# Attention projections on four column tiles, constants built on VectorE, edge scratch moved out of the weight ring

## The chip, the cores and the metric

One core of a Trainium2 chip. The metric is the device time of one launch in microseconds (us). The kernel before: median 733.49 us of 3 runs (733.29 to 733.63).

Engine names are those of the profile: PE is TensorE's matmul, PEld its weight load, DVE VectorE, ACT ScalarE, POOL GpSimd, SP SyncE, whose queue issues the weight transfers.

## The reference

Everything is float32, with N = 96 nodes and D = 1024 features.

```python
# graph attention, 16 heads of 64
h = layernorm(x)
q = h @ wq.T + bq;   k = h @ wk.T + bk;   v = h @ wv.T + bv
q2 = heads(q @ wiq.T + biq); k2 = heads(k @ wik.T + bik); v2 = heads(v @ wiv.T + biv)
mask = full((96, 96), -inf); mask[src, dst] = softplus(etw)[edge_type - 1]   # 3168 edges, the last writer wins
attn = softmax(q2 @ k2.T / 8 + mask)
x = x + (merge(attn @ v2) @ wo.T + bo)
# mixture of experts: 8 experts, each 1024 -> 4096 -> 1024, top 2 of 8 per node
h = layernorm(x)
gates = softmax(top2(h @ gate_w.T))
x = x + sum_e combine[:, e] * (relu(h @ w1[e].T) @ w2[e].T)
```

The seven attention matrices are 4 MB each, the expert matrices 268 MB together, and every weight is used once.

## The kernel before

**Weights.** All weights pass through a ring in SBUF of slots of 128 x 2048 floats (1.05 MB, a "chunk"). SP issues the transfers strictly in program order on one queue: 28 attention chunks (four for each of Q, K, Q2, K2, V, V2, O, in this order), then the expert chunks in pairs of 2 MB. `gslot(g)` places attention chunk g in 20 slots (`GSLOTS`); the first expert also uses two late slots inside `heads`, once the attention has read it (`pv_done`). A slot is reused when `gnn_used` (attention chunks used) or `chunk_used` (expert chunks used) says so; SP waits there, and everything behind waits with it. After the first expert the ring is 16 slots. `AGAIN` counts how many slots that first round leaves to the second expert.

**Edge scratch.** The edge list is turned into the mask on the chip: one-hot matrices of source and destination (`src1h`, `dst1h`), a matrix `same` that finds duplicate edges, and `map_groups`, 33 matmuls in 7 groups that put the codes into a 96 x 96 map. These arrays lie in ring slots 8 to 11 (`early`), the raw rows in slots 6 and 7. SP therefore waits for `rows_ready` before it fills slot 6, and for `map_done` (all 7 groups) before it fills slot 8, which is attention chunk 16.

**Projections.** Q, K, Q2, K2 and V are made transposed (`project_T`): the weight chunk is the stationary operand, in tiles of 128 x 128, and the 96 tokens move; 64 + 64 matmuls give eight column blocks, which ACT copies out with the bias (`proj_read`). V2 and O are made in rows (`project`): the tokens are stationary, 256 weight columns move. PE's order is written by hand: the cell groups of the edge work (rows broadcast by matmul, compared on DVE) lie between the four Q chunks, the map groups around the first Q2 chunk. Then K2, V, the scores, V2, the transposes of the probabilities, `attn @ v2`, O.

**Around it.** POOL builds the constants (identity, triangle, iotas) before PE can begin its first transposes. DVE makes the layer norm, the edge comparisons, the map's maximum and mask, the softmax (ACT has the exponentials) and the sums; after O come the second layer norm, the gate, the routing (`rank`, `count`, job table), and then the expert stage: for each job and half of the hidden size (`unit`), 8 chunks of w1 and 8 of w2, each used by four matmuls on four column tiles (32 tokens stationary, 512 columns moving, lines 827 and 856).

The lines of the wait in question, in SP's program:

```python
if gslot(g) == 6:
    sp_.wait_ge(rows_ready, 1)
if gslot(g) == 8:
    sp_.wait_ge(map_done, NG)
if g >= GSLOTS:
    sp_.wait_ge(gnn_used, g - GSLOTS + 1)
sp_.dma_start(slot(gslot(g)), gnn_w_d[g]).then_inc(gnn_in[g], 16)
```

Of the kernel before, what the change touches and what calls it, by code (L numbers as in the profile page):

```python
# [23 lines left out]
F16 = mybir.dt.float16  # L24
# [5 lines left out]
P = 128  # L30
# [22 lines left out]
EXTRA = 4  # L53
LATE = 2
GSLOTS = RING + EXTRA
SLOTS_ALL = GSLOTS + LATE
# [7 lines left out]
assert UF == 4 * HALF and CT * 4 * P == UF and W1C == KT and W2C == 2 * CT and W1C % 2 == CT % 2 == GSLOTS % 2 == LATE % 2 == AGAIN % 2 == 0 and 0 < AGAIN <= RING  # L64
# [4 lines left out]
CW = D // GC  # L69
NGC = 7 * GC  # L70
assert NG // 2 + 1 == GC


def gslot(g):

    return (g - (NGC - GSLOTS)) % GSLOTS
# [7 lines left out]
def gnn_moe_kernel(nc, x_d, rows_d, cols_d, etw_d, gnn_w_d, colb_d, biv_d, bo_d, gate_d, w1_d, w2_d, out_d):  # L84
    with ExitStack() as ctx:
# [7 lines left out]
        ring = sb("ring", [P, GSLOTS * CHUNK])  # L93

        heads = sb("heads", [P, 3 * HEADS * N])
        assert 3 * HEADS * N >= LATE * CHUNK and 2 * KT * N == HEADS * N

        def slot(s, n=1):
            if s >= GSLOTS:
                return heads[:, (s - GSLOTS) * CHUNK:(s - GSLOTS + n) * CHUNK]  # L100
# [7 lines left out]
        src1h = early[0:N, 2 * EDGES:3 * EDGES].rearrange("p (t j) -> p t j", j=N)  # L108
        dst1h = early[0:N, 3 * EDGES:4 * EDGES].rearrange("p (t j) -> p t j", j=N)
# [5 lines left out]
        qvT_s = sb("qvT", [P, KT * N])  # L115
        koT_s = sb("koT", [P, KT * N])
        qk2T, attn, attnT = (heads[:, i * HEADS * N:(i + 1) * HEADS * N] for i in range(3))
        xT, qvT, koT, q2T, k2T = (t.rearrange("p (k n) -> p k n", n=N) for t in (
            xT_s[:, :], qvT_s[:, :], koT_s[:, :], qk2T[:, 0:KT * N], qk2T[:, KT * N:]))
# [4 lines left out]
        bo_row, biv_row = attn[0:1, 0:D], attnT[0:1, 384:384 + D]  # L124
# [17 lines left out]
        iota_i = sb("iota_i", [N, N], I32)  # L142
        iota_f = sb("iota_f", [N, N])
        iota16 = sb("iota16", [N, N], F16)
        code_i = sb("code_i", [N, EC], I32)
# [7 lines left out]
        merged, mtmp = attnT[0:N, 0:N], attnT[0:N, N:2 * N]  # L153
        mcode_i = attnT[0:N, 2 * N:3 * N].bitcast(I32)
# [3 lines left out]
        colb = sb("colb", [P, 5, KT])  # L158
# [35 lines left out]
        def gathered(b, n):  # L194
# [6 lines left out]
        x_in, rows_in, cols_in, etw_in, colb_in, gate_in, biv_in, bo_in = (  # L201
            sem(s) for s in ("x_in", "rows_in", "cols_in", "etw_in", "colb_in", "gate_in", "biv_in", "bo_in"))
        gnn_in = [sem(f"gnn_in{g}") for g in range(NGC)]
# [11 lines left out]
        bo_ready, biv_ready = sem("bo_ready"), sem("biv_ready")  # L215
# [7 lines left out]
        proj_read = sem("proj_read")  # L223
# [78 lines left out]
        def _(pool):  # L302
            pool.dma_start(cols_i[:, :, :], cols_d).then_inc(cols_in, 16)
            pool.memset(ones[:, :], 1.0).then_inc(pool_step, 1)
            pool.memset(ident[:, :], 1.0).then_inc(pool_step, 1)
            pool.memset(pair16[:, :], 1.0).then_inc(pool_step, 1)
            pool.iota(iota_i[:, :], [[1, N]], base=0, channel_multiplier=0).then_inc(pool_step, 1)
            pool.iota(code_i[:, :], [[SHIFT, EC]], base=0, channel_multiplier=0).then_inc(pool_step, 1)
            pool.wait_ge(pool_step, 5)

            pool.affine_select(out=ident[:, :], in_=ident[:, :], compare_op=ALU.is_equal, fill=0.0, base=0,
                               pattern=[[1, P]], channel_multiplier=-1).then_inc(const_ready, 1)

            pool.affine_select(out=upper[:, :], in_=ones[:, :], compare_op=ALU.is_gt, fill=0.0, base=0,
                               pattern=[[1, N]], channel_multiplier=-1).then_inc(const_ready, 1)
            pool.memset(pair16[0:1, :], float(N)).then_inc(const_ready, 1)
            pool.tensor_copy(iota_f[:, :], iota_i[:, :]).then_inc(const_ready, 1)
            pool.tensor_copy(iota16[:, :], iota_i[:, :]).then_inc(const_ready, 1)
            pool.wait_ge(const_ready, 5)
            pool.tensor_copy(tri16[:, :], upper[:, :]).then_inc(const_ready, 1)  # L320

            pool.iota(lower_i[:, :, :], [[1, E], [-1, E]], base=0, channel_multiplier=0).then_inc(const_ready, 1)
# [3 lines left out]
            pool.wait_ge(biv_in, 16)  # L326
            pool.wait_ge(xT_done, 2)
            pool.partition_broadcast(xn[:, :], biv_row, N).then_inc(biv_ready, 1)
# [3 lines left out]
        def _(act):  # L332
# [5 lines left out]
            act.dma_start(biv_row, biv_d).then_inc(biv_in, 16)  # L338
# [9 lines left out]
            for b in range(2):  # L348
                act.wait_ge(xT_done, b + 1)
                nc.scalar.copy(xT[:, 4 * b:4 * b + 4, :], quarter(bank[b])).then_inc(xT_ready, 1)  # L350
# [6 lines left out]
            banks = {Q: (2, 3), K: (4, 5), Q2: (6, 7), K2: (2, 3), V: (4, 5)}  # L357
            outs = {Q: qvT, K: koT, Q2: q2T, V: qvT, K2: k2T}
            for m in (Q, K, Q2, K2, V):
                for h in range(2):  # L360
                    act.wait_ge(gnn_used, GC * m + 2 * h + 2)
                    for t in range(4 * h, 4 * h + 4):
                        c = P * (t % 4)
                        last = nc.scalar.activation(outs[m][:, t, :], bank[banks[m][t // 4]][:, c:c + N],
                                                    ACT.Identity, bias=colb[:, m, t:t + 1])
                    last.then_inc(proj_read, 1)
# [4 lines left out]
            act.wait_ge(biv_ready, 1)  # L371
            for b in range(4):
                act.wait_ge(probsT_done, b + 1)
                nc.scalar.copy(probsT[:, 4 * b:4 * b + 4, :], quarter(bank[(0, 1, 6, 7)[b]], N)).then_inc(probsT_ready, 1)
            for b in range(2):
                act.wait_ge(pv_done, b + 1)
                nc.scalar.copy(koT[:, 4 * b:4 * b + 4, :], quarter(bank[4 + b])).then_inc(oT_ready, 1)  # L377
            nc.scalar.activation(warm[:, :], warm[:, :], ACT.Sqrt).then_inc(act_step, 1)
            root(2)
# [23 lines left out]
        def _(dve):  # L403
# [26 lines left out]
            nc.vector.memset(warm[:, :], 1.0).then_inc(warm_ready, 1)  # L430
            dve.wait_ge(x_in, 16)
# [20 lines left out]
            dve.wait_ge(const_ready, 8)  # L452
# [6 lines left out]
            step(nc.vector.tensor_copy(t8, code_i[:, :]))  # L459
            steps_done()  # L460
            step(tt(cls, cls, cols[:, 2, :], ALU.add))
            for one_hot, end in ((dst1h, 1), (src1h, 0)):
                step(tt(one_hot, iota16[:, None, :].to_broadcast([N, EC, N]),
                        cols16[:, end, :, None].to_broadcast([N, EC, N]), ALU.is_equal))
            for g in range(NG):
                a, n = g * EG, min(EG, EC - g * EG)
                dve.wait_ge(cell_done, g + 1)
                ins = tt(same[:, a:a + n, :], edge_bank(bank[g % 2], n),
                         cell[:, a:a + n, None].to_broadcast([N, n, N]), ALU.is_equal)
                ins.then_inc(same_done, 1)  # L470
# [16 lines left out]
            for g in range(NG):  # L487
                n = min(EG, EC - g * EG)
                dve.wait_ge(map_done, g + 1)
                nc.vector.tensor_reduce(mtmp if g else merged, edge_bank(bank[g % 4], n).rearrange("p t j -> p j t"),  # L490
# [24 lines left out]
            for b in range(4):  # L515
                s = probs[:, 4 * b:4 * b + 4, :]
                dve.wait_ge(score_done, b + 1)
                step(stt(s, quarter(bank[(0, 1, 6, 7)[b]], N), SCALE, mask[:, None, :].to_broadcast([N, 4, N]),
# [13 lines left out]
            dve.wait_ge(biv_ready, 1)  # L532
            for h in range(2):
                dve.wait_ge(gnn_used, GC * V2 + 2 * h + 2)
                half = slice(h * HALF, (h + 1) * HALF)
                tt(v2[:, half], bank[2 + h][0:N, :], xn[:, half], ALU.add).then_inc(v2_ready, 1)

            step(nc.vector.tensor_copy(kk[:, :, :], iota_f[:, 0:OVER, None].to_broadcast([N, OVER, E])))  # L540
            step(nc.vector.tensor_single_scalar(lower_i[:, :, :], lower_i[:, :, :], 0, ALU.is_gt))
            step(nc.vector.memset(rt[:, 9, 0:1], 0.0))
            for h in range(2):
                dve.wait_ge(gnn_used, GC * O + 2 * h + 2)
# [383 lines left out]
```

## Time and profile before

| | before |
|---|---|
| median of 3 runs | 733.49 us |
| the profiled execution, its own time | 732.87 us |
| its span | 731.1 us |
| busy PE, PEld, DVE, ACT, POOL | 499.5, 206.6, 92.2, 47.7, 5.9 us |
| moved by DMA | 298.95 MB, mean 409 GB/s over the span |
| mean granted clock of PE | 0.875 |

The span runs from the first to the last instruction of the profiled execution; the time of that execution is 1.77 us longer. Busy time is given per engine, and engines work side by side, so the columns don't add up to the span. The granted clock is TensorE's, as a share of 2.4 GHz; 0.50 is 1.2 GHz. "<-" names what an engine waited for.

### The profile page before, as it was taken

Reading aid. Unit: us, or ns where it says so; the run is one execution under the profiler, and the core shown is the slowest. Engines: PE = TensorE matmul, PEld = TensorE weight load, DVE = VectorE, ACT = ScalarE, POOL = GpSimd, SP = SyncE. Lnnn points to the kernel's source line nnn. Section 1 sums busy time; section 2 is a strip of 40 time slices with the busy share of each in tenths; the row PEclk is TensorE's granted clock in tenths of the full one; section 3 lists DMA queues with packets and bytes.
Section 4 is the critical chain, followed back from the end, with each engine's and each line's share of the span. In section 5 each row is a group of like instructions: output and inputs, shape, how many; then the busy total and the mean of one; then the engine's idle time right before and its main releaser. Section 6 shows DMA issues by size and latency. Waiting matters only on the chain.

```text
span 731.1 us, 7598 instructions
## 1 busy us (share of the span) xinstructions
PE 499.5 (68%) x3266; PEld 206.6 (28%) x3266; DVE 92.2 (13%) x220; ACT 47.7 (7%) x108; POOL 5.9 (1%) x20
## 2 busy tenths in 40 slices
PE   0999999789665756656666557655556566665665
PEld 0999987423111311121112111211112111211121
DVE  3473061520000000000000000000000000000000
ACT  1211122100000000000000000000000000000000
POOL 1100000000000000000000000000000000000000
PEclk9999999899978778797788887998989987988798
DMA  8948999899999999999999999999999999999995
GB/s 336 421 191 325 425 427 429 352 388 413 428 429 427 429 430 429 427 427 427 428 430 430 430 427 428 428 427 429 430 430 430 427 427 428 427 429 430 430 430 222
DMA packets 23256, 298.95 MB, mean 409 GB/s; under 512 B 2964, under 2 KB 2964, under 8 KB 3270
## 3 DMA queue, kind: packets, MB, share of 16 engines
q1 hardware_dynamic: 22800, 298.59, 96.6%
q8 instruction: 12, 0.20, 0.1%
q10 hardware_dynamic: 408, 0.09, 0.1%
q0 software_dynamic: 32, 0.04, 0.0%
q14 instruction: 4, 0.03, 0.0%
HBM read 298.32 MB, written 0.39 MB: 409 GB/s over the span
## 4 chain that ended last, share of the span: by engine, by line
DMA 69%; PE 27%; issue 2%; DVE 1%; POOL 0%; ACT 0%; DVEq 0%; SPq 0%; POOLq 0%
DMA ring<-in_w 69%; PE bank L701 10%; PE bank L856 7%; PE bank L712 4%; PE bank L827 2%; PE bank L847 1%; PE bank L810 1%; PE bank L720 0%; PE bank L765 0%; PE bank L783 0%; PE bank L746 0%; PE bank L799 0%; PE bank L732 0%; DVE x_s L676 0%; PE bank L773 0%
## 5 line engine op out<-in xcount | busy, mean ns | idle before, releaser
L827 PE MATMUL bank<-ring,xT 128*32 128x512 f32 x1008 | 158.7, 764 | 100.4 <-DMA ring<-in_w 100.0
L856 PE MATMUL bank<-ring,koT 128*32 128x512 f32 x1024 | 149.7, 714 | 82.9 <-DMA ring<-in_w 76.5
L827 PEld LDWEIGHTS bank<-ring,xT 128*32 128x32 f32 x1008 | 31.3, 128 | 222.7 <-DMA ring<-in_w 158.5
L856 PEld LDWEIGHTS bank<-ring,koT 128*32 128x32 f32 x1024 | 30.0, 118 | 182.3 <-DMA ring<-in_w 120.9
L847 PE MATMUL bank<-x_s,sc 128*96 128x512 f32 x64 | 41.2, 730 | 12.9 <-DVE x_s L676 12.9
L701 PE MATMUL bank<-xT,ring 128*128 128x96 f32 x384 | 46.8, 285 | 0.6 <-ACT xT L350 0.6
L665 DVE COPY koT<-bank 128x512 f32<-128x512 f32 x16 | 11.1, 691 | 283.0 <-PE bank L835 283.0
L701 PEld LDWEIGHTS bank<-xT,ring 128*128 128x128 f32 x384 | 45.9, 201 | 2.1 <-issue 1.1
L676 DVE COPY x_s<-bank 128x512 f32<-128x512 f32 x16 | 11.1, 692 | 239.6 <-PE bank L856 239.6
L392 ACT ACTIVATE qvT<-bank 128x512 f32<-128x512 f32 x16 | 9.6, 597 | 414.0 <-PE bank L827 414.0
L847 PEld LDWEIGHTS bank<-x_s,sc 128*96 128x96 f32 x64 | 9.2, 188 | 50.8 <-DVE x_s L676 31.6
L810 PE MATMUL bank<-xT,xn 96*128 96x96 f32 x144 | 20.5, 304 | 0.6 <-DVE xT L583 0.6
L810 PEld LDWEIGHTS bank<-xT,xn 96*128 96x128 f32 x144 | 19.6, 219 | 0.7 <-DVE xT L583 0.7
L835 PE MATMUL bank<-ident,qvT 128*128 128x128 f32 x64 | 11.0, 296 | 11.1 <-ACT qvT L392 11.1
L397 ACT COPY x_s<-bank 128x512 f32<-128x512 f32 x16 | 9.4, 586 | 114.5 <-PE bank L856 114.5
L835 PEld LDWEIGHTS bank<-ident,qvT 128*128 128x128 f32 x64 | 7.0, 145 | 30.2 <-ACT qvT L392 30.2
L701 PE MATMUL bank<-qvT,ring 128*128 128x96 f32 x128 | 14.7, 276 | 0.0
L701 PE MATMUL bank<-koT,ring 128*128 128x96 f32 x128 | 14.5, 275 | 0.0
L701 PEld LDWEIGHTS bank<-qvT,ring 128*128 128x128 f32 x128 | 14.5, 192 | 0.0
L712 PE MATMUL bank<-ring,koT 128*96 128x256 f32 x64 | 14.1, 380 | 0.6 <-ACT koT L377 0.6
L701 PEld LDWEIGHTS bank<-koT,ring 128*128 128x128 f32 x128 | 14.4, 192 | 0.0
L712 PE MATMUL bank<-ring,qvT 128*96 128x256 f32 x64 | 14.1, 380 | 0.0
(171 smaller groups left out, 167.6 us busy)
## 6 DMA issues: line engine op xcount, KB each, us to landing
ring<-in_w SPq DMA_DIRECT2D x127, 2048.0 KB, 36.1
ring<-in_gnn_w SPq DMA_DIRECT2D x28, 1024.0 KB, 19.8
heads<-in_w SPq DMA_DIRECT2D x1, 2048.0 KB, 14.1
x_s<-in_x SPq DMA_DIRECT2D x1, 384.0 KB, 5.0
out<-x SPq DMA_DIRECT2D x2, 192.0 KB, 2.1
cols_i<-in_cols POOLq DMA_DIRECT2D x1, 37.1 KB, 7.6
gate_w<-in_gate ACTq DMA_DIRECT2D x1, 32.0 KB, 12.1
ring<-in_rows ACTq DMA_DIRECT2D x1, 24.8 KB
```

Of the source, the lines that this page charges most:

```text
L392: nc.scalar.activation(h_s, ps_h[:, :], ACT.Relu).then_inc(h_ready, 1)
L397: nc.scalar.copy(y_s[:, 0:HALF], ps_y[0][:, :]).then_inc(y_ready[0], 1)
L665: nc.vector.tensor_copy(h_T, ps_t[:, :]).then_inc(hT_ready, 1)
L676: nc.vector.tensor_copy(y_s[:, HALF:D], ps_y[1][:, :]).then_inc(y_ready[1], 1)
L701: last = mm(bank[out_banks[h // 2]][:, c:c + N], chunk_tile(g, k)[:, P * t:P * t + P], actT[:, k, :], start=(k == 0), stop=(k == KT - 1))
L712: last = mm(bank[2 + h // 2][0:N, c:c + CW], actT[:, k, :], chunk_tile(g, k), start=(k == 0), stop=(k == KT - 1))
L810: last = mm(bank[b][:, c:c + N], xn[:, k * P:(k + 1) * P], sel, start=True, stop=True)
L827: last = mm(ps_h[SLOTS * j:SLOTS * (j + 1), :], xg[:, k, :], w[:, HALF * j:HALF * (j + 1)], start=(k == 0), stop=(k == W1C - 1))
L835: last = nc.tensor.transpose(ps_t[:, P * c:P * c + P], h_s[:, P * c:P * c + P], ident[:, :])
L847: mm(ps_o[d][0:N, :], sc[:, :], y_s[:, HALF * d:HALF * (d + 1)], start=False, stop=False, skip_group_check=True).then_inc(scat_done[d], 1)
L856: last = mm(ps_y[d][SLOTS * j:SLOTS * (j + 1), :], h_T[:, P * c + SLOTS * j:P * c + SLOTS * (j + 1)], w[:, j, :], start=(c == 0), stop=(c ...
```

## The change

**Projections.** All seven are now made in rows by `project`, with the tokens stationary in three groups of 32 on column tiles 0 to 2. For each of eight k blocks and three column groups of 256, three matmuls (one for each token group) make columns 0 to 767, and a fourth, on tile 3, makes columns 768 to 1023 for one token group in turn. A matrix is 96 matmuls of 128 x 32 weights and 256 columns. Q, K, Q2, K2 and V are needed transposed, so ACT copies two banks to `nat`, PE transposes six 128 x 128 blocks (`to_columns`), which brings the turned columns along, and ACT copies out ten pieces with the bias. V2 and O are assembled from the pieces by ACT and DVE; `biv` is added to the attention output instead of to v2. The weight layout becomes two k blocks a chunk, and from chunk 4 on chunks come in pairs.

**Ring and scratch.** The ring is 18 slots, without late slots in `heads`. `heads` grows a little and holds `same`, `src1h` and `dst1h`; `rows16` lies under `qvT` and `koT` (`qk`). Only the raw rows remain in the ring, in slots 0 and 1. The wait for `map_done` is gone.

**Constants.** DVE builds the iota by doubling, a row number by a 32 x 32 transpose, and from these the identity, the triangles and the masks. POOL keeps three memsets and one broadcast. In PE's order the first four cell groups stand ahead of Q, the other three behind it; the matrices are split into an `early` and a `late` half with the transposes of the matrix before between.

```diff
-EXTRA = 4
-LATE = 2
-GSLOTS = RING + EXTRA
-SLOTS_ALL = GSLOTS + LATE
+EXTRA = 2
+SLOTS_ALL = RING + EXTRA
...
-        rows_i = slot(6, 2)[0:2, 0:EDGES].bitcast(I32)
-        early = slot(8, 4).bitcast(F16)
-        rows16 = early[0:2, 0:EDGES]
-        same = early[0:N, EDGES:2 * EDGES].rearrange("p (t j) -> p t j", j=N)
...
+        rows_i = slot(0, 2)[0:2, 0:EDGES].bitcast(I32)
+        same, src1h, dst1h = (
+            heads[0:N, i * EDGES // 2:(i + 1) * EDGES // 2].bitcast(F16).rearrange("p (t j) -> p t j", j=N) for i in range(3))
...
+        qk = sb("qk", [P, EDGES // 2])
+        qvT_s, koT_s = qk[:, 0:KT * N], qk[:, KT * N:2 * KT * N]
+        rows16 = qk[0:2, :].bitcast(F16)
+        nat = sb("nat", [P, WIDE])
...
             for g in range(NGC):
-                if gslot(g) == 6:
+                if gslot(g) == 0:
                     sp_.wait_ge(rows_ready, 1)
-                if gslot(g) == 8:
-                    sp_.wait_ge(map_done, NG)
-                if g >= GSLOTS:
-                    sp_.wait_ge(gnn_used, g - GSLOTS + 1)
-                sp_.dma_start(slot(gslot(g)), gnn_w_d[g]).then_inc(gnn_in[g], 16)
+                if g < GC:
+                    sp_.dma_start(slot(gslot(g)), gnn_w_d[g // 2, :, CHUNK * (g % 2):CHUNK * (g % 2 + 1)]).then_inc(
+                        gnn_in[g], 16)
+                elif g % 2 == 0:
+                    if g >= SLOTS_ALL:
+                        sp_.wait_ge(gnn_used, g - SLOTS_ALL + 2)
+                    sp_.dma_start(slot(gslot(g), 2), gnn_w_d[g // 2]).then_inc(gnn_in[g], 16)
...
-                if c < GSLOTS:
-                    sp_.wait_ge(gnn_used, NGC - GSLOTS + c + 2)
-                elif c < SLOTS_ALL:
-                    sp_.wait_ge(pv_done, 2)
+                if c < SLOTS_ALL:
+                    sp_.wait_ge(gnn_used, NGC - SLOTS_ALL + c + 2)
...
+            def to_rows(i):
+                act.wait_ge(gnn_used, GC * i + GC)
+                nc.scalar.copy(nat[:, 0:HALF], bank[2 * (i % 2)][:, :])
+                nc.scalar.copy(nat[:, HALF:WIDE], bank[2 * (i % 2) + 1][:, 0:WIDE - HALF]).then_inc(nat_ready, 1)
+
+            def to_columns(i):
+                act.wait_ge(natT_done, i + 1)
+                out, a, b = outs[i], bank[2 * (i % 2)], bank[2 * (i % 2) + 1]
+                for k in range(TURNS):
+                    c = P * (k % 4)
+                    nc.scalar.activation(out[:, k, :], (a if k < 4 else b)[:, c:c + N], ACT.Identity,
+                                         bias=colb[:, i, k:k + 1])
+                for k in range(TURNS, KT):
...
+                last.then_inc(natT_read, 1)
+
+            for i in range(V + 1):
+                to_rows(i)
+                if i == Q2:
+                    act.wait_ge(code_ready, 1)
+                to_columns(i)
...
             nc.vector.memset(warm[:, :], 1.0).then_inc(warm_ready, 1)
+            for q in range(P // T32):
+                step(nc.vector.memset(quad[T32 * q:T32 * (q + 1), :], float(T32 * q)))
+            step(nc.vector.memset(iota_s[:, 0:1], 0.0))
+            w = 1
+            while w < P:
+                steps_done()
+                step(ts(iota_s[:, w:2 * w], iota_s[:, 0:w], float(w), None, ALU.add))
+                w *= 2
...
+            ts(ident[:, :], iota_s[:, :], row_no[:, 0:1], None, ALU.is_equal).then_inc(ident_ready, 1)
...
+            def project(i, actT, chunks):
+                a, b = bank[2 * (i % 2)], bank[2 * (i % 2) + 1]
+                for c in chunks:
+                    g = GC * i + c
+                    if g in gnn_in:
+                        pe.wait_ge(gnn_in[g], 16)
+                    w = slot(gslot(g)).rearrange("p (k n) -> p k n", n=D)
+                    for kk in range(GK):
+                        k = GK * c + kk
+                        for q in range(THIRDS):
+                            out = a[:, 256 * q:256 * (q + 1)] if q < 2 else b[:, 0:256]
+                            first = k == 0 and q != 1
+                            for j in range(TOKENS):
+                                mm(out[T32 * j:T32 * (j + 1), :], actT[:, k, T32 * j:T32 * (j + 1)],
+                                   w[:, kk, 256 * q:256 * (q + 1)], start=first, stop=(k == KT - 1),
+                                   skip_group_check=True)
+                            last = mm(out[N:P, :], actT[:, k, T32 * q:T32 * (q + 1)], w[:, kk, WIDE:D],
+                                      start=first, stop=(k == KT - 1), skip_group_check=True)
+                    last.then_inc(gnn_used, 1)
...
+            early, late = range(0, 2), range(2, GC)
+            pe.wait_ge(ident_ready, 1)
+            transposes(xn, (6, 7), N, xT_done, xn_ready)
...
+            cells(range(4))
+            project(Q, xT, range(GC))
+            cells(range(4, NG))
+            project(K, xT, early)
+            to_columns(Q)
+            project(K, xT, late)
+            pe.wait_ge(natT_read, 1)
+            project(Q2, qvT, early)
+            to_columns(K)
+            project(Q2, qvT, late)
+            pe.wait_ge(natT_read, 2)
+            project(K2, koT, early)
             pe.wait_ge(same_done, NG)
             pe.wait_ge(code_ready, 1)
+            to_columns(Q2)
             map_groups(range(4))
+            project(K2, koT, late)
             map_groups(range(4, NG))
+            pe.wait_ge(natT_read, 3)
+            project(V, xT, early)
+            to_columns(K2)
+            project(V, xT, late)
```

## Rows read from the trace of the kernel before

**Rows 1.** The page's DMA queues: packets, MB, share of 16 engines' span.

```profile
q1 hardware_dynamic: 22800, 298.59, 96.6%
```

**Rows 2.** Stretches: length, busy time (instructions) by engine, granted clock, DMA share, GB/s.

```profile
core 0: us, PE busy (x) PEld busy (x) DVE busy (x) ACT busy (x) POOL busy (x), PEclk, DMA share, GB/s
0.00:10.00 10.00, 0.00 (x0) 0.00 (x0) 3.84 (x12) 1.69 (x3) 1.46 (x8) 1.00 0.79 265
10.00:40.00 30.00, 23.47 (x166) 21.56 (x167) 14.81 (x18) 6.01 (x14) 4.44 (x12) 1.00 1.01 421
40.00:65.00 25.00, 25.00 (x245) 25.00 (x245) 17.72 (x34) 3.11 (x12) 0.00 (x0) 1.00 0.46 181
140.00:155.00 15.00, 13.37 (x93) 5.26 (x96) 6.60 (x41) 0.89 (x2) 0.00 (x0) 0.79 0.73 292
190.00:700.00 510.00, 316.33 (x1878) 77.63 (x1874) 24.26 (x52) 17.14 (x32) 0.00 (x0) 0.84 1.01 429
720.00:725.00 5.00, 4.74 (x26) 0.81 (x18) 0.00 (x0) 0.58 (x1) 0.00 (x0) 0.69 0.34 140
```

**Rows 3.** SP's waits, 0 to 200 us: for whom, total us, times, longest.

```profile
SPq L269 <- PE bank L827: 46.7, 9, 15.0
SPq L263 <- PE bank L732: 35.5, 1, 35.5
```

**Rows 4.** PE's instructions in time: start, length, line, operation, count, idle before.

```profile
15.96 1.54 PE L720 MATMUL bank<-ident,xn 96*128 96x96 f32 x8 [15.96 <-POOL tri L320]
...
37.40 14.53 PE L701 MATMUL bank<-xT,ring 128*128 128x96 f32 x128
...
116.32 14.05 PE L712 MATMUL bank<-ring,koT 128*96 128x256 f32 x64 [0.57 <-ACT koT L377]
...
142.56 8.89 PE L827 MATMUL bank<-ring,xT 128*32 128x512 f32 x64 [0.38 <-ACT xT L385]
```

**Rows 5.** Weight loads of the first expert chunks in time, four to a group.

```profile
143.42 0.20 PEld L827 LDWEIGHTS bank<-ring,xT 128*32 128x32 f32 x4 [0.66 <-issue]
...
144.27 0.20 PEld L827 LDWEIGHTS bank<-ring,xT 128*32 128x32 f32 x4 [0.66 <-issue]
...
147.41 0.12 PEld L827 LDWEIGHTS bank<-ring,xT 128*32 128x32 f32 x4 [0.31 <-issue]
...
147.84 0.12 PEld L827 LDWEIGHTS bank<-ring,xT 128*32 128x32 f32 x4 [0.31 <-issue]
```

**Rows 6.** DVE and POOL ahead of the first transposes, in time.

```profile
5.77 1.28 DVE L417 BATCH_NORM_STATS2 stat<-x_s 96x6 f32<-96x512 f32 x2 [4.88 <-DMA x_s<-in_x]
...
9.40 1.79 DVE L448 CAST ring<-ring 2x3168 f16<-2x3168 int32 x1
...
14.10 0.21 POOL L307 IOTA iota_i<- 96x96 int32 x1 [11.54 <-issue]
```

**Rows 7.** DVE's edge work in time: one-hots, one pair of compares, triangle, the addition behind.

```profile
16.75 6.82 DVE L463 TENSOR_TENSOR ring<-iota,cols 96x3168 f16<-96x3168 f16 x2
...
24.77 1.22 DVE L468 TENSOR_TENSOR ring<-bank,ec 96x480 f16<-96x480 f32 x2 [1.20 <-PE bank L746]
...
37.99 1.80 DVE L472 TENSOR_TENSOR ring<-ring,tri 96x3168 f16<-96x3168 f16 x1
...
47.23 1.21 DVE L483 TENSOR_TENSOR x_s<-x_s,x 96x1024 f32<-96x1024 f32 x1
```

**Rows 8.** Copies of ACT out of PSUM, and four 128x128 transposes, in time.

```profile
28.78 1.04 ACT L364 ACTIVATE qvT<-bank,colb 128x96 f32<-128x96 f32 x4 [7.73 <-PE bank L701]
...
151.52 0.60 ACT L392 ACTIVATE qvT<-bank 128x512 f32<-128x512 f32 x1 [9.02 <-PE bank L827]
...
152.18 0.66 PE L835 MATMUL bank<-ident,qvT 128*128 128x128 f32 x4 [0.34 <-ACT qvT L392]
```

**Rows 9.** DVE in time: the first masked score, the sum behind O.

```profile
97.33 0.55 DVE L518 SCALAR_TENSOR_TENSOR heads<-bank,mask 96x384 f32<-96x384 f32 x1 [34.08 <-PE bank L765]
...
130.41 0.69 DVE L546 TENSOR_TENSOR x<-bank,x_s 96x512 f32<-96x512 f32 x1 [5.49 <-PE bank L712]
```

**Rows 10.** Chain of waits, two pieces of a pattern that repeats: start, length, what.

```profile
209.08 1.97 PE bank L856 x16
211.07 37.56 DMA ring<-in_w
```

More of the change, by code:

```diff
@@ L458, in _, with compare @@
             step(ts(cls, cols[:, 2, :], 0.0, 4.0, ALU.is_equal, ALU.mult))
[L459 removed]
+            step(ts(t8, iota_f[:, 0:EC], float(SHIFT), None, ALU.mult))
             steps_done()
             step(tt(cls, cls, cols[:, 2, :], ALU.add))
+            def compare(g):
+                a, n = g * EG, min(EG, EC - g * EG)
+                dve.wait_ge(cell_done, g + 1)
+                tt(same[:, a:a + n, :], edge_bank(bank[4 + g % 4], n),
+                   cell[:, a:a + n, None].to_broadcast([N, n, N]), ALU.is_equal).then_inc(same_done, 1)
+            for g in range(4):
+                compare(g)
             for one_hot, end in ((dst1h, 1), (src1h, 0)):
@@ L464, in _ @@
                         cols16[:, end, :, None].to_broadcast([N, EC, N]), ALU.is_equal))
[L465 to L470, printed above, removed]
+            for g in range(4, NG):
+                compare(g)
             dve.wait_ge(same_done, NG)
@@ L687, in _ @@
             mm = nc.tensor.matmul
-            def chunk_tile(g, k):
-                return slot(gslot(g)).rearrange("p (k n) -> p k n", k=KT)[:, k, :]
-            def project_T(m, actT, out_banks, chunks=range(GC)):
-                for h in chunks:
-                    g = GC * m + h
-                    pe.wait_ge(gnn_in[g], 16)
-                    for t in range(2):
-                        c = P * (2 * (h % 2) + t)
-                        for k in range(KT):
-                            last = mm(bank[out_banks[h // 2]][:, c:c + N], chunk_tile(g, k)[:, P * t:P * t + P],
-                                      actT[:, k, :], start=(k == 0), stop=(k == KT - 1))
-                    last.then_inc(gnn_used, 1)
@@ L705, in project @@
-            def project(m, actT):
-                for h in range(GC):
-                    g = GC * m + h
-                    pe.wait_ge(gnn_in[g], 16)
-                    c = CW * (h % 2)
-                    for k in range(KT):
-                        last = mm(bank[2 + h // 2][0:N, c:c + CW], actT[:, k, :], chunk_tile(g, k), start=(k == 0),
-                                  stop=(k == KT - 1))
-                    last.then_inc(gnn_used, 1)
+            def project(i, actT, chunks):
[16 more added lines that the diff above has]
+                                      start=first, stop=(k == KT - 1), skip_group_check=True)
+                    last.then_inc(gnn_used, 1)
@@ L716, in transposes, with to_columns @@
+            def to_columns(i):
+                pe.wait_ge(nat_ready, i + 1)
+                for k in range(TURNS):
+                    b, c = bank[2 * (i % 2) + k // 4], P * (k % 4)
+                    last = nc.tensor.transpose(b[:, c:c + P], nat[:, P * k:P * (k + 1)], ident[:, :])
+                last.then_inc(natT_done, 1)
             def transposes(src, dst_banks, rows_in, done, src_ready):
@@ L722, in transposes, with cells @@
                     last.then_inc(done, 1)
+            def cells(groups):
+                for g in groups:
+                    a, n = g * EG, min(EG, EC - g * EG)
+                    if g >= 4:
+                        pe.wait_ge(same_done, g - 3)
+                    mm(bank[4 + g % 4][0:N, 0:n * N], pair16[:, :], rows16[:, a * N:(a + n) * N], start=True,
+                       stop=True).then_inc(cell_done, 1)
             def map_groups(groups):
                 for g in groups:
-                    b = bank[g % 4]
+                    b = bank[4 + g % 4]
                     if g >= 4:
```

206 lines of the change are left out of this document (96 added, 110 removed).

## The prediction

> **What bounds the kernel now.** I read the table by stage first, because the page's shares average stages with different limits. The weights come in through one DMA queue that carries nearly all the bytes [rows 1]. From 190 to 700 us it moves 429 GB/s with a DMA share of 1.01, while PE is busy 316 of 510 us: that long stage is the stream's, and nothing that an engine does faster there can be seen in the time. Before it there are two places in which the stream stands still [rows 2]. From 40 to 65 us the mean is 181 GB/s, from 140 to 155 us it is 292. Against 425 GB/s, between the 421 of 10 to 40 us and the later 429, (425 - 181) x 25 / 425 = 14.4 us of stream are missing in the first; in the second, against 429, (429 - 292) x 15 / 429 = 4.8 us. PE is busy in both (25.00 of 25, 13.37 of 15), so a reader who looks at PE alone sees a full engine and no hole. The list of the queue's own waits says why [rows 3]: SP stood 35.5 us at line 263 until the last map matmul of line 732, since chunk 16 goes to ring slot 8 and the edge arrays lie in slots 8 to 11; and 15.0 us at line 269 until an expert matmul of line 827 gave back a slot. A wait of 35.5 us makes a hole of only 14.4 because 16 chunks were already queued.
>
> So the time is: the stream's bytes at its rate, its start, its end, and the holes. The change is worth what it does to the holes, and at most 19.2 us of them.
>
> **Hole one: the edge arrays leave the ring.** After the change `same`, `src1h` and `dst1h` lie in `heads`, `rows16` in `qk`; only the raw rows stay in the ring (slots 0 and 1), so SP's one early wait is for `rows_ready` ahead of chunk 10. The cast that gives it ends at 9.40 + 1.79 = 11.2 us [rows 6]. By 10 us 2.65 MB have moved [rows 2], of which some 2.2 MB (two chunks of 1.05 MB) are weights, so at 2.45 to 2.5 us a chunk the queue needs chunk 10 at 10 + 8 x 2.49 = 30 us. Cover 19 us; nothing waits. From chunk 18 on a pair waits for `gnn_used` of the pair 18 chunks earlier: the Q chunks 0 and 1, due when the queue is through with chunk 17 at 49 us. Hence hole one goes if PE has Q started by then, and in general if PE is never more than about 40 us behind the landing.
>
> **What a projection costs PE.** Before, one matrix is 128 matmuls in 14.53 us (line 701, 114 ns each, set by its weight load of 128 columns) or 64 of 256 columns in 14.05 us (line 712, 220 ns each) [rows 4]; the stream brings a matrix (4.19 MB) in 9.8 us. That is why PE falls behind it. After: 24 groups of four matmuls (128x32 weights, 256 columns, four column tiles). The trace has this form with 512 columns in the expert stage: the four weight loads of a group come every 0.43 us at full clock (147.41, 147.84) and every 0.85 us at 1.2 GHz (143.42, 144.27) [rows 5]; the second group of loads takes 0.12 us and lies beside the matmuls. For 256 columns I take half: 0.215 us a group, 5.2 us a matrix (10.2 at 1.2 GHz). The bounds: at 114 ns a matmul, the load-paced line 701, 96 x 0.114 = 10.9; if the four did not overlap at all, 96 x 0.220 = 21.1. I take 5.2, as the nearest row has the same 32-column tiles. Which clock level PE has is a second question: the stage with PE 62% busy was granted 0.84, those in which it had no gap 1.00 [rows 2], and after the change PE has gaps, since 6 us of work stand against 9.8 of landing. A rule of the Trainium skill speaks against the change here: TensorE: Matmul & The Clock Gate, section Loop structure matters more than you think, calls a loop that waits for a DMA between bursts of matmuls the bad one, whose matmuls run cold. By that rule every projection would be at 1.2 GHz, and the time would be rival (b)'s 728; the 0.84 says that it holds for a part of them. I take the row. Added on PE are six 128x128 transposes a matrix, five times: line 835 does four in 0.66, so 1.0 us [rows 8].
>
> **What it costs ScalarE.** Before, 8 biased copies (4 in 1.04 us); after, two wide copies (0.60 for 512 columns, I take 0.35 for 256), six biased copies (1.6) and four short ones (0.2 each): 3.3 us a matrix against 2.1 [rows 8]. It lies beside the next matrix's first half on PE and beside the stream's 9.8 us; if that cover were gone and all stood in series, a matrix would take 5.2 + 1.0 + 3.3 = 9.5, still inside 9.8. The waits that this adds: PE's `nat_ready` in front of the transposes, with the second half of the next matrix queued behind it, and `natT_read` in front of the matrix that uses the columns.
>
> **The edge work.** DVE's chain to `code_ready` was 6.82 (one-hots), 4 us of compares (1.22 for two groups) and 9.2 (from 37.99 to 47.23) [rows 7]: 20 us. It began at 16 us, held by POOL's constants, and its compares waited for PE between Q chunks; after, it begins at 11.2, with the first cells ahead of Q, and ends at about 33 us. It is needed when K2's first half is done: chunk 13 lands at 10 + 12 x 2.47 = 39.6, plus 2.6. Cover 9 us; without it K2 and the map move by what is missing, which still costs the stream nothing while the slack below holds.
>
> **Constants on DVE, POOL emptied.** PE's first transpose was at 15.96, released by POOL, which had idled 11.54 us in front of its iota [rows 4, 6]. After, some 18 small DVE instructions of 0.06 to 0.28 us (about 4 us) run while DVE waits for `x` until 5.77 [rows 6]; PE starts at about 8.5. If that cover were gone, the start would be 4 us later. If the 11.5 us come back in front of POOL's `partition_broadcast`, it ends near 18 us, and DVE asks for it at 33. Both 0. The dropped `biv` broadcast and the moved masks also 0.
>
> **Hole two: the end of the attention.** The ring is 18 slots instead of 22, so the buffer is 4 x 2.45 = 9.8 us shorter. O's last chunk lands at 10 + 26 x 2.45 = 73.7, expert chunk 17 at 117.8, and by then the pair of expert chunk 18 must be under way: the first two expert chunks used by 116. PE: Q from 12.4 us (rows cast, cells); from then it waits for landings, V's last chunk at 54 + 2.6 = 56.7; scores. From the first masked score (97.33) to O's first matmul (116.32) the kernel before takes 19.0 us with V2 inside [rows 4, 9]; the same from 57.6 gives O at 77, its end at 82. From O's end (130.41) to the first expert matmul (142.56) it is 12.2; the tail copies, the added third add and both statistics behind O's last chunk add 1.5 (two 0.69 pieces were hidden in part). First expert matmul 96, two chunks 1.7 to 3.4: 99. Slack 17 us. Hole two goes too.
>
> **The sum.** Own execution 732.87 (span 731.1 and 1.77 around it), minus 14.4, minus 4.8, minus the rate: chunks in pairs run at 429 instead of 421 [rows 2], worth 0 to 1.2 on 25 MB, I take 0.6. That is 713.1. From the other side: 298.59 - 2.3 MB at 429 GB/s behind 10 us is 690.6, so the stream ends at 700.6; before it ended near 721.6 (140 x 5 = 0.7 MB behind 720), 9.5 us before the end of the span: 710.1, and 1.77: 711.9. I take the middle, 712.5, and add the 0.62 by which the median of the runs (733.49) stands above the profiled one: 713.1, rounded to 713. Own range 711 to 715.
>
> **Rivals.** (a) Only part of hole two closes, because a matrix costs PE more: load-paced at 10.9 + 1.0 us, O ends 7 x 10.9 + 5 + 12.4 + 10 = 104, first expert matmul 118, chunks used at 120 against 116: 4 us, 717. For it: 256 columns are shorter than any tiled matmul in the trace. Against: line 701 loads 128 columns, here 32. (b) The clock, as weighed above. At 1.2 GHz throughout: 7 x 10.2 + 5 x 2 + 12.4 + 20 = 114, first expert matmul 128, used at 131, hole 15: 728. For it: the 0.84. Against: 12.2 us of work in each 9.8 keeps PE busy without a gap, and such stretches were granted 1.00 (40 to 65 us, PE busy 25.00 of 25); it corrects itself. (c) Slower: the column tiles do not overlap with different weights at 256 columns, 21.1 us a matrix: 12.4 + 7 x 21.1 + 5 + 10 = 175, expert start 189, hole 189 - 113 = 76, 789. It decides where the first expert matmul is later than 113 + 19 = 132 us; that is 10 us earlier than before, as the ring is shorter. Against: rows 5. (d) The change fills hole one and the stream gives it back later: from 183 us on the chain of waits is the DMA of an expert chunk again and again, with 2 to 4 us of PE between [rows 10], so there is no later stage with time to lose.
>
> **How the numbers follow.** Forecast 82%; (a) with anything between 715 and 722, 10%; (b) 4%; (c) 3%; (d) or no change 1%. Range 711 to 719, which takes in (a). A measurement of this kernel can tell about 0.2% (1.5 us) from no change: faster 0.95, same 0.01, slower 0.04.
>
> **What would show it.** Right: no stretch of 5 us under 380 GB/s between 10 and 690 us; SP's longest wait in the first 200 us not behind a map matmul; line 712's successor near 5.5 us a matrix, with idle time released by DMA; first expert matmul near 96. Wrong: low GB/s between 110 and 135 us, (a) to (c), told apart by the pace of the groups and the granted clock; or a steady stage under 427 GB/s.

## The result and the profile after

The kernel after takes 721.65 us (median of 4 runs, 720.03 to 723.53) against 733.56 of the kernel before beside it; the ratio is 0.9836, with a 95% interval of [0.982, 0.9853]. The direction is as forecast, the size is not: 12 us instead of 20, outside 711 to 719. The profiled execution took 720.77 us, its span 717.7.

The page after: span, busy PE, and the stream by 40 slices of 17.9 us.

```profile
span 717.7 us, 8830 instructions
PE 487.6 (68%) x3872; PEld 161.0 (22%) x3872; DVE 95.3 (13%) x239; ACT 54.7 (8%) x134; POOL 2.9 (0%) x10
...
GB/s 339 424 426 424 426 426 280 419 428 428 427 428 428 428 428 429 428 427 430 429 426 429 430 426 429 430 426 428 431 426 428 430 427 427 431 427 427 430 428 221
```

The first hole is gone, but the seventh slice has one: the second hole of [rows 2] is still there, only earlier. Stretches of after, columns as in [rows 2]:

```profile
20.00:75.00 55.00, 55.00 (x960) 33.54 (x952) 23.57 (x41) 13.34 (x50) 0.00 (x0) 1.00 1.01 425
...
115.00:130.00 15.00, 12.34 (x95) 5.50 (x93) 7.93 (x55) 1.09 (x3) 0.00 (x0) 0.89 0.62 242
```

From 115 to 130 us (429 - 242) x 15 / 429 = 6.5 us of stream are missing. The first row is the surprise: PE is busy 55.00 of 55 us. The prediction had it waiting for landings there. SP's waits from 0 to 200 us:

```profile
SPq L276 <- PE bank L742: 60.8, 9, 12.0
SPq L276 <- PE bank L879: 51.0, 11, 16.7
...
SPq L270 <- DVE qk L481: 5.9, 1, 5.9
```

No map matmul stands there any more ([rows 3] had 35.5 us), and the wait for the raw rows is short; the longest is for the first expert matmuls (line 879). When these came is in PE's instructions in time:

```profile
106.17 0.39 PE L739 MATMUL bank<-ring,qk 128*32 128x256 f32 x3
106.19 0.38 PE L742 MATMUL bank<-ring,qk 128*32 128x256 f32 x1
108.83 3.44 PE L843 MATMUL bank<-x,ident 96*96 96x512 f32 x4 [2.27 <-DVE x L583]
...
117.84 2.34 PE L862 MATMUL bank<-xT,xn 96*128 96x96 f32 x16 [0.59 <-DVE xT L619]
120.56 1.93 PE L879 MATMUL bank<-ring,xT 128*32 128x512 f32 x8 [0.38 <-ACT xT L399]
```

O ends at 106.6 instead of 82, and the first expert matmul comes at 120.56 instead of 96 ([rows 4]: 142.56 before). The reason can be counted. Groups of PE's matmuls between 12 and 110 us, columns as in the page's fifth part:

```profile
L739 PE MATMUL bank<-ring,qk 128*32 128x256 f32 x576 | 44.1, 390 | 3.0 <-ACT qk L364 2.3 <-DVE qk L574 0.7
L742 PE MATMUL bank<-ring,qk 128*32 128x256 f32 x192 | 44.0, 390 | 0.0
L739 PE MATMUL bank<-ring,xT 128*32 128x256 f32 x432 | 34.2, 397 | 0.0
L742 PE MATMUL bank<-ring,xT 128*32 128x256 f32 x144 | 34.1, 397 | 0.0
L751 PE MATMUL bank<-ident,nat 128*128 128x128 f32 x30 | 4.4, 282 | 0.0
```

The first four lines are 576 + 192 + 432 + 144 = 1344 instructions for seven matrices, 192 each; the program has 96. **Each of these float32 matmuls of the program runs as two instructions.** Not every instruction of PE does: the transposes of line 751 stand there 30 times, six for each of five matrices, as in the program. Lines 739 and 742 run side by side, so the seven take 44.1 + 34.2 = 78.3 us, 11.2 each, against 5.2 forecast. The pace of four instructions, in time:

```profile
41.61 0.39 PE L739 MATMUL bank<-ring,qk 128*32 128x256 f32 x3
41.63 0.38 PE L742 MATMUL bank<-ring,qk 128*32 128x256 f32 x1
41.82 0.39 PE L739 MATMUL bank<-ring,qk 128*32 128x256 f32 x3
41.84 0.38 PE L742 MATMUL bank<-ring,qk 128*32 128x256 f32 x1
```

Four instructions, called a four below, come every 0.215 us, as forecast to the third digit, but they are half of a group; a group of the program's four matmuls takes 0.43, a matrix 24 x 0.43 = 10.3.

**A ledger that replaces "the holes add".** In after, the first expert matmul at 120.56 left 6.5 us missing. So the latest moment at which it can begin without a hole is about 114.0 us with 18 slots, and without a hole the profiled execution would have been 720.77 - 6.5 = 714.2. If each further slot moves the latest moment by one chunk, 2.45 us, it is 114.0 + 4 x 2.45 = 123.8 with the 22 slots of before. The kernel before began at 142.56 [rows 4], 18.8 us late: 714.2 + 18.8 = 733.0, and it took 732.87. By this ledger the hole at 40 to 65 us is no cost of its own; it only takes early what the end of PE's chain takes anyway. The experiments were made to tell the two readings apart, and to find the term that was mis-sized.

### The profile page after: what moved, and what is told of

Same layout as the page of the kernel before. It is cut to its first block, busy times and chain, and to the rows that moved or that the text cites. A ratio compares the mean times of both kernels' runs of the same rounds, so it can differ in the third digit from the quotient of the medians.

```text
span 717.7 us, 8830 instructions
## 1 busy us (share of the span) xinstructions
PE 487.6 (68%) x3872; PEld 161.0 (22%) x3872; DVE 95.3 (13%) x239; ACT 54.7 (8%) x134; POOL 2.9 (0%) x10
## 4 chain that ended last, share of the span: by engine, by line
DMA 75%; PE 21%; DVE 1%; ACT 1%; issue 0%; DVEq 0%; ACTq 0%
DMA ring<-in_w 74%; PE bank L739 11%; PE bank L908 6%; PE bank L879 1%; DMA etw<-in_etw 1%; PE bank L751 1%; PE bank L843 0%; PE bank L899 0%; PE bank L768 0%; PE bank L862 0%; PE bank L816 0%; PE bank L742 0%; PE bank L835 0%; DVE qk L481 0%; PE bank L851 0%
## 5 line engine op out<-in xcount | busy, mean ns | idle before, releaser
L879 PE MATMUL bank<-ring,xT 128*32 128x512 f32 x1024 | 166.9, 788 | 100.3 <-DMA ring<-in_w 99.9
L908 PE MATMUL bank<-ring,qk 128*32 128x512 f32 x1024 | 149.1, 712 | 83.7 <-DMA ring<-in_w 76.8
L879 PEld LDWEIGHTS bank<-ring,xT 128*32 128x32 f32 x1024 | 32.1, 128 | 228.4 <-DMA ring<-in_w 165.2
L908 PEld LDWEIGHTS bank<-ring,qk 128*32 128x32 f32 x1024 | 30.0, 119 | 183.7 <-DMA ring<-in_w 121.9
L701 DVE COPY qk<-bank 128x512 f32<-128x512 f32 x16 | 11.1, 691 | 290.7 <-PE bank L887 290.7
L739 PE MATMUL bank<-ring,qk 128*32 128x256 f32 x576 | 44.1, 390 | 3.0 <-ACT qk L364 2.3
L742 PE MATMUL bank<-ring,qk 128*32 128x256 f32 x192 | 44.0, 390 | 0.0
L406 ACT ACTIVATE qk<-bank 128x512 f32<-128x512 f32 x16 | 9.6, 597 | 424.0 <-PE bank L879 424.0
L739 PE MATMUL bank<-ring,xT 128*32 128x256 f32 x432 | 34.2, 397 | 0.0
L742 PE MATMUL bank<-ring,xT 128*32 128x256 f32 x144 | 34.1, 397 | 0.0
L739 PEld LDWEIGHTS bank<-ring,qk 128*32 128x32 f32 x576 | 23.9, 113 | 20.6 <-ACT qk L364 2.6
L742 PEld LDWEIGHTS bank<-ring,qk 128*32 128x32 f32 x192 | 21.3, 113 | 0.0
L739 PEld LDWEIGHTS bank<-ring,xT 128*32 128x32 f32 x432 | 17.7, 114 | 14.7 <-issue 3.7
L887 PE MATMUL bank<-ident,qk 128*128 128x128 f32 x64 | 11.9, 314 | 11.1 <-ACT qk L406 11.1
L742 PEld LDWEIGHTS bank<-ring,xT 128*32 128x32 f32 x144 | 16.1, 114 | 0.0
L887 PEld LDWEIGHTS bank<-ident,qk 128*128 128x128 f32 x64 | 7.6, 155 | 31.2 <-ACT qk L406 31.2
```

What stands on the lines that cost most here:

```text
L406: nc.scalar.activation(h_s, ps_h[:, :], ACT.Relu).then_inc(h_ready, 1)
L701: nc.vector.tensor_copy(h_T, ps_t[:, :]).then_inc(hT_ready, 1)
L739: mm(out[T32 * j:T32 * (j + 1), :], actT[:, k, T32 * j:T32 * (j + 1)], w[:, kk, 256 * q:256 * (q + 1)], start=first, stop=(k == KT - 1), s ...
L742: last = mm(out[N:P, :], actT[:, k, T32 * q:T32 * (q + 1)], w[:, kk, WIDE:D], start=first, stop=(k == KT - 1), skip_group_check=True)
L879: last = mm(ps_h[SLOTS * j:SLOTS * (j + 1), :], xg[:, k, :], w[:, HALF * j:HALF * (j + 1)], start=(k == 0), stop=(k == W1C - 1))
L887: last = nc.tensor.transpose(ps_t[:, P * c:P * c + P], h_s[:, P * c:P * c + P], ident[:, :])
```

## Experiments

Medians; the kernel before took 733.59 us beside the first four and 734.40 beside the last three, which ran on another chip than the first four.

### Half of the projection matmuls

```diff
-                    for kk in range(GK):
+                    for kk in range(1):
...
-                                   w[:, kk, 256 * q:256 * (q + 1)], start=first, stop=(k == KT - 1),
+                                   w[:, kk, 256 * q:256 * (q + 1)], start=first, stop=(c == GC - 1),
```

> The kernel after with half of the projection matmuls left out (of each chunk only its first k block is multiplied, so the attention works on half of the features and its result differs). Theory A (one ledger: the stream has one latest moment, near 114 us with 18 slots, at which the first expert matmul must begin; every us later is a hole of one us; the kernel after was at 120.6 because a matrix costs 10.4 us of PE, two passes for each matmul of the program): a matrix falls to about 5.2 us, PE then waits for landings, the first expert matmul is near 100, no hole, 714 us (713 to 715). Rival B (the step on the holes was right and the steady stream or the end is slower than read): the time stays at 720 to 722. Rival C (ScalarE's copies and the waits between set the pace, not the matmuls): less than half of the 7 us comes back, 717 to 720.

713.89 us (713.23 to 715.12). The kernel leaves out every second k block, so its attention has another result; it streams the same weights. PE's first expert matmul, and two stretches:

```profile
94.61 1.08 PE L879 MATMUL bank<-ring,xT 128*32 128x512 f32 x4 [0.38 <-ACT xT L399]
```

```profile
40.00:83.00 43.00, 32.14 (x519) 21.25 (x515) 23.64 (x60) 18.57 (x55) 0.00 (x0) 1.00 1.01 426
...
90.00:130.00 40.00, 26.82 (x190) 8.41 (x190) 9.38 (x58) 1.68 (x4) 0.00 (x0) 0.91 1.00 426
```

With a matrix at the price that the prediction had put in, the first expert matmul comes at 94.6 (forecast 96), there is no hole, and the time is the forecast's. So the path that the prediction drew from the projections to the first expert matmul holds once this term is right, where both holes are closed; B and C fall. Whether the holes add, this run can't tell. The 714 that this kernel reaches is also the time without a hole by the ledger.

### The late slots given back

```diff
+LATE = 2
+GSLOTS = RING + EXTRA
+SLOTS_ALL = GSLOTS + LATE
...
+            if s >= GSLOTS:
+                return heads[:, (s - GSLOTS) * CHUNK:(s - GSLOTS + n) * CHUNK]
...
+                elif c < SLOTS_ALL:
+                    sp_.wait_ge(pv_done, 2)
```

> The kernel after with the two late slots in heads given back (ring 18 + 2, as before had 20 + 2), projections unchanged. Theory A: the latest moment moves by 2 x 2.45 = 4.9 us, from 114 to 119, PE's chain is as before at 120.6, so the hole shrinks from 6.5 to 1.6 us: 716 us (715 to 718). Rival B: 720 to 722. Rival C (the chain is what it is for another reason, but the ledger holds): 716 as well.

716.75 us (716.48 to 720.14). PE's chain is where it was, and the stream lost less:

```profile
120.71 9.72 PE L885 MATMUL bank<-ring,xT 128*32 128x512 f32 x64 [0.38 <-ACT xT L405]
```

```profile
115.00:130.00 15.00, 12.67 (x89) 5.21 (x87) 7.65 (x54) 0.49 (x2) 0.00 (x0) 0.77 0.89 355
```

(429 - 355) x 15 / 429 = 2.6 us are missing instead of 6.5. Buffer at the end of the attention is worth what the ledger says, with no engine a bit faster.

### Only the scratch moved, on the kernel before

```diff
-EXTRA = 4
+EXTRA = 2
...
-        early = slot(8, 4).bitcast(F16)
-        rows16 = early[0:2, 0:EDGES]
...
+        rows16 = sb("rows16", [2, EDGES], F16)[:, :]
+        same, src1h, dst1h = (
+            heads[0:N, i * EDGES // 2:(i + 1) * EDGES // 2].bitcast(F16).rearrange("p (t j) -> p t j", j=N) for i in range(3))
...
-                if gslot(g) == 8:
-                    sp_.wait_ge(map_done, NG)
```

> The kernel before with only the edge scratch moved out of the ring (into heads, with the wait for map_done gone) and the ring at 18 + 2 slots to pay for it; old projections, constants on POOL. Theory A (ledger): the first hole is not a cost of its own, it only takes early what the end of the chain would take anyway; the first expert matmul stays near 142.6 us, the latest moment falls from 124 to 119: about 4.9 us slower than before, 738 us (736 to 740). Rival D (the prediction's reading: the holes add, the first is worth 14.4 us by itself, the second grows by 4.9): 724 us (721 to 727).

The ring pays for the moved arrays with two slots, so the ledger's latest moment is 118.9 us. 737.54 us (737.10 to 740.67); the ratio to before is 1.0061 [1.0043, 1.0079], so 0.6% slower. This is the run that decides between the readings. Stretches of it:

```profile
40.00:85.00 45.00, 45.00 (x425) 45.00 (x423) 18.31 (x35) 6.22 (x24) 0.00 (x0) 1.00 1.02 423
85.00:135.00 50.00, 48.39 (x328) 39.10 (x326) 16.90 (x38) 10.29 (x24) 0.00 (x0) 1.00 0.73 269
140.00:150.00 10.00, 9.62 (x62) 4.45 (x65) 5.33 (x38) 0.49 (x2) 0.00 (x0) 0.66 0.48 167
```

The first hole is gone to the last microsecond (423 GB/s where [rows 2] had 181), and the time did not get better: (429 - 269) x 50 / 429 + (429 - 167) x 10 / 429 = 18.6 + 6.1 = 24.7 us are now missing behind it. By the ledger it was 143.26 - 118.9 = 24.4. D, the prediction's reading, expected 724 and falls.

### Only the constants moved, on the kernel before

```diff
-            dve.wait_ge(const_ready, 8)
...
+            ts(ident[:, :], iota_s[:, :], row_no[:, 0:1], None, ALU.is_equal).then_inc(ident_ready, 1)
...
-            pe.wait_ge(const_ready, 6)
+            pe.wait_ge(ident_ready, 1)
```

> The kernel before with only the constants moved from POOL to VectorE. PE can then begin Q at about 12.7 instead of 18.1 us. Theory A: PE's whole chain is earlier by 4 to 5.4 us, and the time by as much: 728 to 730 us, though SP's first wait (map_done) ends earlier too. Rival D (only the holes' own conditions count, the start of PE does not): no change, 733 us, or what the earlier map gives to the first hole alone.

724.61 us (722.43 to 730.36), 9 us better, more than either theory had put. Where it comes from, in PE's instructions in time:

```profile
10.19 6.73 PE L706 MATMUL bank<-xT,ring 128*128 128x96 f32 x32 [0.57 <-ACT xT L338]
...
134.68 9.30 PE L833 MATMUL bank<-ring,xT 128*32 128x512 f32 x64 [0.38 <-ACT xT L373]
```

In this order Q does not wait for the rows: it begins at 10.2, 7.9 us earlier than before, not the 5.4 of the expectation, which had taken the start from the kernel after. The whole chain is 7.9 us earlier (134.68 against 142.56 in [rows 4]), and the ledger gives 714.2 + 134.7 - 123.8 = 725.1. This run does not tell the two readings apart, as SP's wait for the map fell too, from 35.5 to 28.7 us. The profiled execution was the longest of the four (730.36), 5.3 us above the ledger; in it some 2 us more of stream are missing between 160 and 175 us. Why it has these, and where the other 3 us come from, was not tried.

### The kernel after once more, with its waits filled, and with both

```diff
+            def busy(b, n):
+                for _ in range(n):
+                    mm(bank[b][:, 0:P], ident[:, :], ident[:, :], start=True, stop=True)
+
             pe.wait_ge(ident_ready, 1)
+            busy(4, 9)
             transposes(xn, (6, 7), N, xT_done, xn_ready)
+            busy(4, 6)
             pe.wait_ge(rows_ready, 1)
...
+            busy(2, 9)
             pe.wait_ge(natT_read, 5)
             project(V2, qvT, range(GC))
...
+            busy(0, 3)
             pe.wait_ge(oT_ready, 2)
             project(O, koT, range(GC))
+            busy(7, 9)
```

> The kernel after once more, beside the two below on the same chip: 720 to 724 us; first expert matmul near 120.5, and about 6.5 us of stream missing between 115 and 130 us.

721.40 us (719.43 to 722.96). The profiled execution was the one at 722.96, and its first expert matmul came at 123.36, 2.8 us later than in the first profile. Half of that came in Q, which began 0.76 us later, behind the raw rows, and had more fours at half pace; it is still there at O's end (108.0 against 106.6). The other half came behind O. The four instructions of line 843 were shorter than in the first profile (2.78 against 3.44 us), but the transposes and the gate ran at the lower clock (granted 0.50 from 112 to 118 us):

```profile
110.28 2.78 PE L843 MATMUL bank<-x,ident 96*96 96x512 f32 x4 [2.27 <-DVE x L583]
112.85 1.49 PE L758 MATMUL bank<-ident,xn 96*128 96x96 f32 x8
114.98 2.88 PE L851 MATMUL bank<-gate_w,xT 128*96 128x96 f32 x16 [0.65 <-DVE xT L588]
...
123.36 9.52 PE L879 MATMUL bank<-ring,xT 128*32 128x512 f32 x64 [0.38 <-ACT xT L399]
```

```profile
115.00:130.00 15.00, 12.67 (x76) 7.10 (x80) 7.67 (x54) 1.01 (x3) 0.00 (x0) 0.67 0.38 141
```

The first profile had 1.08 and 1.60 us for the transposes and the gate. In place of the expected 6.5 us, (429 - 141) x 15 / 429 = 10.1 us of stream are missing; the ledger has 123.36 - 114.0 = 9.4. So part of the difference between these two executions is the clock that PE happens to have on the chain that now sets the end.

> The kernel after with matmuls of the identity, into banks that are free, put where PE waits (before the first transposes, ahead of the rows, ahead of V2, ahead of O and behind O); nothing else changed. Theory A with the clock as a term: in the kernel after the first ten groups of Q ran at 0.43 instead of 0.215 us (2.1 us), V2's first eight likewise (1.7), the four seeding matmuls behind O took 3.44 instead of 1.96 (1.5). If the added matmuls hold the clock at 2.4 GHz, the first expert matmul comes 4 to 5 us earlier, near 116, and the time falls to 716 to 718, with a smaller scatter. Rival E (the granted clock does not follow such filling, or the fillers stand in the way): 720 to 724.

715.15 us (714.35 to 716.43), just under the 716 to 718 expected. Q and the first expert matmul:

```profile
12.27 0.39 PE L739 MATMUL bank<-ring,xT 128*32 128x256 f32 x3
12.29 0.38 PE L742 MATMUL bank<-ring,xT 128*32 128x256 f32 x1
12.48 0.39 PE L739 MATMUL bank<-ring,xT 128*32 128x256 f32 x3
...
116.11 2.79 PE L889 MATMUL bank<-ring,xT 128*32 128x512 f32 x12 [0.38 <-ACT xT L399]
```

In the kernel after, Q began like this (two fours and the start of the third; then the stretch):

```profile
12.73 0.65 PE L739 MATMUL bank<-ring,xT 128*32 128x256 f32 x3
12.75 0.64 PE L742 MATMUL bank<-ring,xT 128*32 128x256 f32 x1
13.16 0.65 PE L739 MATMUL bank<-ring,xT 128*32 128x256 f32 x3
13.18 0.63 PE L742 MATMUL bank<-ring,xT 128*32 128x256 f32 x1
13.59 0.65 PE L739 MATMUL bank<-ring,xT 128*32 128x256 f32 x3
...
10.00:20.00 10.00, 9.03 (x100) 4.29 (x104) 9.85 (x13) 2.90 (x4) 1.29 (x1) 1.00 1.02 428
```

With the waits filled the fours of Q come every 0.215 us from the second on; the first ten in after came every 0.43. That this was the clock is inferred from the pace: the granted clock of that stretch reads 1.00, but V2's first fours ran at the same 0.43 us where it reads 0.54 (80 to 82 us). The chain ends 4.45 us earlier, and 4.3 of these are there when line 843 begins (104.51 against 108.83). Behind that line the gain of 1.5 us that was expected of it came (1.96 us instead of 3.44), but the gather took 3.55 us instead of 2.34. The ledger gives 714.2 + 116.1 - 114.0 = 716.3; rival E falls.

> Both together: late slots and filled waits. Theory A: the latest moment is 119, the first expert matmul near 116, no hole: 714 us (713 to 715.5), as with half of the matmuls left out. Under rival E: as the late slots alone, 716.7.

714.52 us (714.30 to 714.97), the ratio to before 0.973 [0.9711, 0.975]. No hole is left:

```profile
115.00:130.00 15.00, 12.98 (x102) 4.25 (x105) 6.61 (x41) 0.89 (x2) 0.00 (x0) 0.87 1.01 428
```

It is the best version, 6.9 us under the kernel after beside it, and it stands at the time of the kernel with half of the matmuls: the chain is off the path.

### All runs by the ledger

| kernel | slots | latest moment | first expert matmul | by the ledger | profiled execution |
|---|---|---|---|---|---|
| before | 22 | 123.8 | 142.56 | 733.0 | 732.87 |
| after (gives the two constants) | 18 | 114.0 | 120.56 | 720.8 | 720.77 |
| after, once more | 18 | 114.0 | 123.36 | 723.6 | 722.96 |
| half of the matmuls | 18 | 114.0 | 94.61 | 714.2 | 715.12 |
| late slots | 20 | 118.9 | 120.71 | 716.0 | 716.78 |
| scratch only, on before | 20 | 118.9 | 143.26 | 738.6 | 737.54 |
| constants only, on before | 22 | 123.8 | 134.68 | 725.1 | 730.36 |
| waits filled | 18 | 114.0 | 116.11 | 716.3 | 715.61 |
| both | 20 | 118.9 | 116.11 | 714.2 | 714.97 |

Where the first expert matmul comes before the latest moment, nothing is added to 714.2. All but one are within 1.1 us. The one is 5.3 us above; the median of its four runs (724.61) fits, but the chains of the other three were not seen.

## Why the prediction was wrong

**The step that failed: "What a projection costs PE".** It took the four weight loads that come every 0.43 us [rows 5] for one group of four matmuls of the program. They are half a group: `unit` has 8 chunks x 4 = 32 matmuls for w1, and the row of line 827 says x64 [rows 4]; line 701 has 64 a matrix in the program and x128 in its row, which the prediction quoted as "128 matmuls", and the text ahead of it as 64 + 64. Counting the program's matmuls against a row's count would have shown the factor of two before anything was run. The prediction even had the right price in another place: its "two chunks 1.7 to 3.4" under hole two is what eight matmuls of the program take at four fours of 0.43 us, where its own step would have given 0.86. Its bounds carry the same slip, as 0.114 and 0.220 us are times of one instruction: with 192 of them a matrix, load-paced would be 21.9 us and without overlap 42.2. The term is 10.3 us a matrix at full clock, not 5.2: seven matrices, 36 us more on PE. The Trainium skill, FP8 and Floating Point Precision, section TensorE Precision Notes, has true FP32 as four passes through the array. With the four column tiles side by side, 256 columns x 4 / 2.4 GHz = 0.427 us a group is an estimate from that page; the trace agrees, its group took 0.43.

**What followed from it.** PE was not waiting for landings but never caught up; the slack of 17 us at the end of the attention became a lag of 6.5. Rival (a) had nearly the price, 10.9 us a matrix, and its 10% for 715 to 722 covers the result. That was luck: it named a pace set by weight loads, while from 20 to 75 us the loads were busy 33.54 of 55 us and the matmuls 55.00, and it took one instruction for one matmul. It put 717; the profiled execution came out 3.8 us above that, 2.6 of them because (a)'s chain ended at 118 and the real one at 120.6. The clock alone cost the real chain 3.8: ten fours of Q and eight of V2 ran at half pace, 2.1 and 1.7 us, as the filled waits showed.

**A second step failed without moving the sum: "hole one" and "hole two" as terms that add.** With the scratch moved and the ring two slots shorter, the first hole went and the time rose by 4 us; the two slots alone are worth 4.9 by the ledger, so closing the hole gave back 1 us at most. What sets the time is one moment, the first expert matmul, against the depth of the ring; the sum came out the same only because it assumed that both holes close. The prediction's own break-even of 132 us, "10 us earlier than before, as the ring is shorter", already held the ledger.

**Right, point by point.** The stream's rate (429 before, 428 to 429 after) and its end; the time without a hole, 713.1, where the runs reach 713.9 and 714.5. The wait for the raw rows: no stall of the stream. The constants on DVE: they ran from 0.8 to 4.5 us and the first `x` statistics began at 5.2. POOL stood 10.88 us in front of `partition_broadcast`, by the profile for the row of `bo` to land, so whether its idle stretch of before came back was not seen; the broadcast ended at 14.9, and DVE asked for it at 36.6. ScalarE's copies: 0.96 us for the two wide ones and 2.3 for the ten others, as forecast. `code_ready` came at 36.6 instead of 33, and no one waited for it.

**Rival (b), the clock.** In the kernel after PE never waited for a landing in the projections, and its granted clock was 1.00 from 20 to 75 us; (b), 1.2 GHz throughout, falls. In the kernel with half of the matmuls it did, six times (the matmul that waited, what for, total us, times, longest; then the stretch from 30 to 40 us):

```profile
PE bank L739 <- DMA ring<-in_gnn_w: 8.7, 6, 2.2
...
30.00:40.00 10.00, 7.82 (x102) 4.73 (x102) 4.27 (x3) 3.13 (x12) 0.00 (x0) 0.83 1.00 424
```

Behind the longest of these waits, 2.19 us up to 32.2, the fours came every 0.43 us and the granted clock was 0.57 from 32 to 34 us and 0.58 from 34 to 36. Behind the other five, 0.3 to 1.8 us, it was 1.00, and from 40 to 83 us it was 1.00 throughout with PE busy 32.14 of 43. The Trainium skill, TensorE: Matmul & The Clock Gate, section Loop structure matters more than you think, says that a loop with a long wait for a DMA ahead of its matmuls runs cold. The trace agrees for one wait of the six. In the kernel after the clock did cost time, but at the start and behind waits for other engines.

## What to carry to other kernels

Behind a ring of buffers a stall early in the stream is not a cost of its own: find the last moment by which the consumer must be ready, shift it by the ring's depth, and price every edit by what it does to that one difference. Compare a row's count with the program's before using its pace: two instructions for one matmul make a factor of two that no duration shows. Buffer that is free late (two slots under finished data) can be worth as much as a faster engine: here 4.9 us by themselves (721.65 to 716.75).

## What was not expected of the hardware

Matmuls that do nothing but fill waits made the rest faster: 715.15 against 721.40 us, with 36 matmuls of the program added. Before them the first ten fours of Q ran at half pace though PE had done its transposes shortly before; with PE busy from 4.0 us on, Q had full pace almost at once. And a wait of the same length does not always cost the same: behind 2.35 us for ScalarE, V2's first fours came every 0.43 us in the kernel after (first pair of lines), while behind 2.36 us in the kernel with half of the matmuls they came every 0.215 almost at once (second pair). Why, no run here shows.

```profile
78.40 0.65 PE L739 MATMUL bank<-ring,qk 128*32 128x256 f32 x3 [2.35 <-ACT qk L364]
78.81 0.66 PE L739 MATMUL bank<-ring,qk 128*32 128x256 f32 x3
...
64.62 0.42 PE L739 MATMUL bank<-ring,qk 128*32 128x256 f32 x3 [2.36 <-ACT qk L364]
64.86 0.39 PE L739 MATMUL bank<-ring,qk 128*32 128x256 f32 x3
```
